# Causal attention: the third head's biased scores ahead of the low part and the output add, the deviations ahead of the fourth subtraction

## What was changed

On VectorE, in groups 0 and 3 the bias of the third head (i = 2) is added directly after those of the first two, ahead of `low_x` in group 0 and of the output add in group 3. Groups 1 and 2 keep their order. On GpSimd, in group 3 `deviations` of the batch two ahead comes before `below`, and `prep_n` stays behind it.

```diff
         def iteration(b, par):
             for g in range(GROUPS):
+                if g == 3 and not (isinstance(b, int) and b + 2 >= NB):
+                    deviations(b + 2)
                 below(b, g)
                 if g == 2 and not (isinstance(b, int) and b + 1 >= NB):
                     lanes_of_q(b + 1, 1 - par)
                 if g == 3 and not (isinstance(b, int) and b + 2 >= NB):
-                    deviations(b + 2)
                     prep_n(b + 2)
...
                 if attend:
                     free_prob(b, g)
-                    add_bias(b, g, 0)
-                    add_bias(b, g, 1)
+                    for i in range(3 if g in (0, 3) else 2):
+                        add_bias(b, g, i)
                 if g == 3 and not first(b):
                     dve.wait_ge(s["wo"], b)
                     dve.wait_ge(s["xb"], b)
...
                 if g == 0 and prep:
                     low_x(b + 1)
-                if attend:
+                if attend and g in (1, 2):
                     add_bias(b, g, 2)
                 if m is not None:
                     normalise(*m)
```

## The computation

```python
x = x + attn_a(layernorm(x))
# attn_a: 16 heads of 8
q, k, v = (heads(x @ W) for W in (Wq, Wk, Wv))
sim = einsum('bhid,bhjd->bhij', q, k) * scale + bias[None]   # bias from rel_emb by distance
sim = where(causal_mask, -max, sim)
out = einsum('bhij,bhjd->bhid', softmax(sim), v)
return out @ Wo + bo
```

## Where the time went without the edit

| what | value |
|---|---|
| median of 3 runs | 1283.26 us |
| profiled execution, its own time | 1285.37 us |
| profiled execution, span | 1283.6 us |
| busy over the whole span: PE, DVE, ACT, POOL | 93%, 71%, 65%, 64% |
| busy in 60 to 300 us: PE, DVE, ACT, POOL | 96%, 81%, 91%, 60% |

### Profiler output for the unedited kernel

One profiled execution on the slowest core, in us unless ns is written; L12 is line 12 of the kernel. 1 busy time (PEld: TensorE's weight loads), 2 busy tenths in 40 slices (PEclk: granted clock), 3 DMA queues, 4 the chain that ended last, 5 costly groups with the idle time before them and its releaser, 6 DMA issues. The chain is left out here.

```text
span 1283.6 us, 36685 instructions
## 1 busy us (share of the span) xinstructions
PE 1197.3 (93%) x12618; PEld 950.1 (74%) x12618; DVE 910.4 (71%) x2918; ACT 830.3 (65%) x2312; POOL 821.2 (64%) x906
## 2 busy tenths in 40 slices
PE   5999999997999997999999999999999998898997
PEld 3666666665877776787877878787878886686786
DVE  3788888877676764777787777777787765377656
ACT  3899889997655544666676656566766665446444
POOL 4666566656823642878988778878888785342441
PEclk9999999998999997999999999999999999899998
DMA  8000000000024310000000000000000000022202
GB/s 161 15 1 1 0 1 1 0 1 2 1 91 133 92 37 1 2 2 2 1 0 1 0 1 0 1 0 0 1 0 1 0 1 1 1 69 89 84 27 67
DMA packets 34370, 28.54 MB, mean 22 GB/s; under 512 B 4011, under 2 KB 30412, under 8 KB 34252
## 3 DMA queue, kind: packets, MB, share of 16 engines
q1 hardware_dynamic: 31916, 25.61, 7.2%
q10 hardware_dynamic: 2336, 1.57, 0.7%
HBM read 24.65 MB, written 2.52 MB: 21 GB/s over the span
## 5 line engine op out<-in xcount | busy, mean ns | idle before, releaser
L1864 ACT ACTIVATE b_arena<-b_S,b_shift 128x256 f32<-128x256 f32 x512 | 237.5, 483 | 198.9 <-DVE b_shift L1928 196.6
L1670 POOL TENSOR_TENSOR b_arena<-b_arena,b_r_sum 128x512 f32<-128x512 f32 x256 | 260.9, 1041 | 97.8 <-DVE b_r_sum L1935 97.4
L1928 DVE TENSOR_REDUCE b_shift<-b_S 128x2 f32<-128x512 f32 x256 | 158.8, 681 | 53.2 <-PE b_S L1759 53.1
L236 POOL TENSOR_TENSOR a_prob<-a_prob,a_shift 128x256 f32<-128x256 f32 (+1 forms) x128 | 103.2, 828 | 114.2 <-DVE a_shift L522 114.2
L1768 PE MATMUL b_K<-identity,b_arena 128*128 128x128 f32 x1024 | 134.2, 277 | 8.4 <-ACT b_v L1851 4.6
L1768 PEld LDWEIGHTS b_K<-identity,b_arena 128*128 128x128 f32 x1024 | 111.4, 140 | 23.4 <-issue 14.0
L318 PE MATMUL a_K<-identity,a_prob 128*128 128x128 f32 x768 | 120.0, 281 | 8.4 <-DVE a_o L534 7.9
L1783 PE MATMUL b_K<-b_arena,b_v 128*64 128x256 f32 x1024 | 124.6, 385 | 1.8 <-DVE b_arena L1940 1.8
L1864 ACT ACTIVATION_READ_ACCUMULATOR b_arena<-b_S,b_shift 128x1 f32 x512 | 109.0, 213 | 0.0
L522 DVE CUSTOM_DVE_ANT_0 a_prob<-a_S,a_bias 128x256 f32<-128x256 f32 x256 | 107.4, 420 | 0.0
L1783 PEld LDWEIGHTS b_K<-b_arena,b_v 128*64 128x64 f32 x1024 | 68.2, 136 | 50.1 <-issue 20.6
(11 more groups left out here) (285 smaller groups left out, 3342.1 us busy)
## 6 DMA issues: line engine op xcount, KB each, us to landing
normed<-f_l_rows SPq DMA_DIRECT2D x16, 256.0 KB, 5.1
f_w_w_in<-wg SPq DMA_DIRECT2D x32, 128.0 KB, 2.5
f_w_w_in<-wu SPq DMA_DIRECT2D x32, 128.0 KB, 2.7
f_w_w_down<-wd SPq DMA_DIRECT2D x32, 128.0 KB, 3.0
out<-tokens SPq DMA_DIRECT2D x3, 512.0 KB, 3.2
a_bias<-a_bias_by_distance SPq DMA_DIRECT2D x16, 64.0 KB, 4.0
a_bias<-a_bias_by_distance ACTq DMA_DIRECT2D x16, 64.0 KB, 6.4
b_w_out<-b_wqk SPq DMA_DIRECT2D x2, 256.0 KB, 5.4
```

The lines of the kernel that those rows point to most:

```text
L236: last = nc.gpsimd.tensor_tensor(two, two, shift[:, GH * (g % 2):GH * (g % 2) + 2, t:t + 1].broadcast_to([128, 2, cols.stop - cols.start]) ...
L1670: nc.gpsimd.tensor_tensor(prob[at][:, :, :], prob[at][:, :, :], r, ALU.mult).then_inc(s["scaled"], 1)
L1864: last = nc.scalar.activation(prob[at][:, t, :], S[i][:, N * t:N * t + N], ACT.Exp, bias=shift[:, at, t:t + 1], accum_out=total[:, at, t:t ...
L1928: nc.vector.tensor_reduce(shift[:, at, :], S[i][:, :].rearrange("p (t k) -> p t k", t=NH), AX.X, ALU.max, negate=True).then_inc(s["mx"], 1)
```

## A guess before measuring

VectorE was taken to set the pace in group 0, TensorE having its own work in groups 1 and 2. Waits of 8.7 and 3.2 us gave 11.9; 80 per cent, 9.5 us, off 1283.3 gave 1273.8 us, range 1269.5 to 1279.5.

## On the chip

| kernel | median | range |
|---|---|---|
| before, timed beside it | 1282.88 us | 1280.06 to 1283.78 |
| after | 1268.01 us | 1266.63 to 1269.39 |

A forecast was written before the change was run, and what follows sets the result against it.

The forecast's parts named there:

- both holes: VectorE idle in group 0 for ScalarE's high part (0.61 us) and in the last group for the projection (0.21 us); both filled.
- the later output add: Last group: the output add ends 0.3 us later, when TensorE still has transposes to do.
- The discount of one fifth: Only 80 per cent of 11.9 us counted, 9.5 us: ScalarE and TensorE, over 90 per cent busy, could take over.
- the two waits: VectorE's waits before the low part, 15 times 0.58 (8.7 us), and the output add, 15 times 0.21 (3.2 us).
- 0.58 and 0.21 us: Per-batch waits: low part 7.0 us over 12; output add 3.0 us over 14.
- The deviations: GpSimd's two operations, about 1 us, move into 0.93 us idle before the fourth subtraction, delaying it 0.15 us off the path.
- the normalised tile: GpSimd's tile comes nearly 1 us earlier, taking 0.1 us off group 0.
- the low part's input: Group 0: the low part starts at about 182.3 to 182.4, as before; what follows comes some 0.5 us earlier.
- The way to a slower kernel: Deviations hold the fourth subtraction past ScalarE's turn, 0.4 us in 14 batches, nothing won elsewhere: 1289 us; slower 0.03.

## Afterwards

### Why the direction was right and the size too small

**The main cause.** The kernel became 14.9 us faster (1282.88 to 1268.01 us) because VectorE's chain of work, from the scores' arrival to the fourth head's maximum, sets how long groups 0 and 3 of each batch last, and the change took two holes out of that chain. In group 0 the hole was the wait for ScalarE's high part, in group 3 the wait for the projected output. Group 0 fell from 4.73 to 4.07 us and group 3 from 4.40 to 4.14 us, groups 1 and 2 stayed at 4.28 and 4.39; over the attention this is 14.4 us. That it is VectorE's chain was shown for group 0 by adding one VectorE operation just ahead of the fourth head: it moved that head by 0.72 us, the group grew by 0.72 us, and the kernel took 1279.27 us. For group 3 it rests on undoing the move there, which gave back the 4.40 us. The hole in group 0 closed fully only because GpSimd's deviations moved as well: with both moves on VectorE but not that one, the kernel took 1273.11 us.

**Where the gain lies: right.** The prediction named both holes, held that VectorE's work stays the same, and that the later output add would hold nothing back. After the change both waits are gone from VectorE's list, and so is ScalarE's for the third maximum (9.5 us over 26 before). The add ends 3.09 us into group 3 and not 2.85, 0.24 us later where 0.3 were forecast, and holds nothing back. In groups 1 and 2 VectorE waits for the transposed output (14.8 us over 28 waits before, 14.7 after), which the change does not touch. With the move in group 3 undone the kernel took 1273.38 us and group 3 lasted 4.40 us, so that move alone is worth 5.4 us by the medians, 3.5 us by the attention's end in the traces; the profiled executions differ by some us in later code that is the same.

**The discount of one fifth: wrong, and the largest miss.** The prediction added the two waits, over 15 batches, to 11.9 us, and then took 80 per cent of it, 9.5 us, because ScalarE and TensorE were over 90 per cent busy here and either could take over. In group 0 neither did. TensorE's weight load for the next scores still stands idle 0.24 us until VectorE's last maximum in the changed kernel; no run added work to TensorE. With one more copy of 0.39 us on ScalarE in every group 0, group 0 lasted 4.08 us and the kernel took 1269.45 us; 5.9 us of added work cost 0.45 us at the attention's end. A busy share says how much work an engine has in a batch, not whether it arrives late where others wait for it. Without the discount the forecast is 1271.4 us, inside the range. Of the 5.4 us between forecast and measured gain, the discount is 2.4 us, the size of the holes 1.9 us (next paragraph), and what the traces have beyond that sum, mostly from the second batch, 0.6 us; the last 0.5 us lie between the traces' 14.4 us and the medians' 14.9. The Trainium skill, Perfetto Trace Analysis, section "Identifying the Most-Contended Engine", says to take the engine with the highest occupancy as the one to optimise first; it adds that matmul busy time is not a good measure of how close TensorE is to its best. The trace here goes the other way for ScalarE: between 60 and 290 us of the kernel before ScalarE was busy 207.7 of 230 us and VectorE 185.1, and it was VectorE's order that paid. The same page, section "Optimization Strategy", tells to look for the gaps between an engine's slices and what ends them, and by that the trace agrees.

**The holes read from the wait list: 0.58 and 0.21 us were too small.** The groups became shorter by 0.66 and 0.26 us (medians). The lines for it, group 0 before, group 3 before, and group 0 after:

```profile
181.72 0.08 DVE L522 DVE_READ_ACCUMULATOR2_ANT a_shift<- 128x1 f32 x1
182.42 0.42 DVE L507 TENSOR_TENSOR a_xt_lo<-a_K,a_xt_hi 128x256 fp32r<-128x256 f32 x1 [0.61 <-ACT a_xt_hi L407]
...
195.18 0.08 DVE L522 DVE_READ_ACCUMULATOR2_ANT a_shift<- 128x1 f32 x1
195.48 0.42 DVE L570 TENSOR_TENSOR tokens<-tokens,a_K 128x256 f32<-128x256 f32 x1 [0.22 <-PE a_K L338]
...
173.87 0.09 DVE L523 DVE_READ_ACCUMULATOR2_ANT a_shift<- 128x1 f32 x1
173.87 0.42 DVE L508 TENSOR_TENSOR a_xt_lo<-a_K,a_xt_hi 128x256 fp32r<-128x256 f32 x1
```

In the kernel before, the last accumulator read of the second head starts at 181.72 and takes 0.08 us, and the wait is counted from its end. When the next operation is ready it starts together with that read, as the low part does in the kernel after, where the third head's last read and the low part both start at 173.87. So the step from one start to the next, 181.72 to 182.42, is 0.70 us, and the idle time in the list is 0.61. In group 3 it is 0.30 us (195.18 to 195.48) against 0.22 us in the list, of which 0.04 us are lost again, as the step from the add to the next operation is 0.38 us after (169.72 to 170.10) and was 0.34 before (195.48 to 195.82). The full sum by starts is 15 times 0.92, 13.8 us, where the prediction had 11.9. The waits were read from 60 us on; before that, group 0 of the second batch alone became 1.30 us shorter and not 0.66, which is about what the traces' 14.4 us have beyond 13.8.

**The deviations: right in time, too small in weight.** The prediction expected them to delay the fourth subtraction by 0.15 us; it starts 2.29 us into group 3 in both kernels. It expected the normalised tile nearly 1 us earlier; it came 0.81 us earlier against the start of group 0, and 1.06 us against that of group 3. It then put this at 0.1 us a group, outside the sum, while assuming in another sentence that the low part's input would still be ready by the same time in the group. These two belong together. GpSimd's tile hangs on the start of group 3, so a shorter group 3 makes it later in group 0. With both moves on VectorE but the deviations left in their place, the low part started 3.04 us into the group and not 2.67, VectorE idled again, group 0 lasted 4.44 us, and the kernel took 1273.11 us: they are worth 5.1 us in this company (6.2 us by the attention's end in the traces). Alone they gave 2.8 us (1280.80 us, against 1283.58 for the kernel before timed beside it; 3.5 us by the traces). The two moves on VectorE alone took 10.5 us off (1283.58 to 1273.11), near the 9.5 us that were forecast, but that is luck: what was lost there is a wait that begins with GpSimd's late tile (3.4 us over 12 ahead of the low part in VectorE's list), not time of a busy ScalarE or TensorE.

**The way to a slower kernel** that was named, deviations that hold the subtraction back past ScalarE's turn, did not occur: there was 0.93 us of idle time, and the two operations fitted into it.

**Was it ScalarE's earlier start?** The third head's early scores also ended ScalarE's own wait for them. What ScalarE does last before TensorE's next scores are the copies of the probabilities; in group 0 they start 0.25 us ahead of those scores before (184.13 against 184.38) and 0.46 us after the change (174.81 against 175.27):

```profile
184.13 0.84 ACT L444 COPY a_prob_t<-a_K 128x384 f32<-128x384 f32 x2
...
174.81 0.85 ACT L445 COPY a_prob_t<-a_K 128x384 f32<-128x384 f32 x2
```

With the copy of 0.39 us added on ScalarE they start only 0.17 us ahead (175.53 against 175.70), later than in the kernel before, and group 0 still lasts 4.08 us. So group 0 does not owe its gain to an earlier ScalarE.

**What stays open.** In group 3 no work was added to ScalarE, and in neither group to TensorE. Whether filling VectorE's hole in group 3 with something else would have gained as much was not tried.

### What to carry to other kernels

When an in-order engine's stream sets the pace of a stage, a wait in the middle of it was paid in full every time here, and work that is already possible should stand ahead of the wait; its worth was the distance from start to start, not the idle time in the wait list. Don't cut such a sum by the busy shares of other engines: follow the one that might take over to the point where others need its result, and read the room there. When a stage gets shorter, look again at what is timed from its beginning by another engine: here moving two small operations was worth 2.8 us alone and 5.1 us beside the other moves.

### What the runs showed of the hardware that was not expected

A VectorE add of two 128x256 f32 tiles that both lie in SBUF took 0.79 us beside a GpSimd subtraction. It is the operation that was added ahead of the fourth head in group 0, in the kernel of 1279.27 us:

```profile
L581 DVE TENSOR_TENSOR a_spare<-a_bias x15: 417/791/821, 22.0 to 269.1; 128x256 f32<-128x256 f32 x15
```

The columns after the count are the shortest, median and longest duration in ns. The shortest is the first one, started at 21.98 us, when GpSimd's subtraction had ended at 20.68:

```profile
19.07 1.61 POOL L237 TENSOR_TENSOR a_prob<-a_prob,a_shift 128x256 f32<-128x256 f32 x2 [4.06 <-DVE a_shift L524]
...
21.98 0.42 DVE L581 TENSOR_TENSOR a_spare<-a_bias 128x256 f32<-128x256 f32 x1
```

In a batch in the middle of the attention the add ran from 181.06 to 181.85, and GpSimd's subtraction until 181.57. VectorE's low part of the same size, with one input in PSUM, took 0.42 us in the same kernel (0.419 to 0.425), also beside GpSimd. The Trainium skill, SBUF — State Buffer, section "Who interferes with whom", says that a VectorE instruction with two SBUF inputs contends with a GpSimd instruction that reads SBUF. The trace agrees: 0.42 us in the one add without GpSimd's work, 0.79 to 0.82 us in the fourteen that began inside a GpSimd subtraction, each of which ended 0.27 to 0.29 us after GpSimd's operation did. All fourteen began 1.08 to 1.11 us into the subtraction, so how the delay depends on that stays open.
